# Five regroupings in a graph network on one core, with a counting row in PSUM

### What is the reference?

```python
# relational convolution
Hr = einsum('ni,rio->nro', feat, einsum('rb,bio->rio', w_comp, weight))
out = relu(segment_sum(Hr[src, etypes] * norm, dst) + feat @ loop_weight + h_bias)

# one of five convolution layers; the last one's output is added to x
agg = segment_sum(x[src], dst) / maximum(deg, 1)
out = relu((0.1 * x0 + 0.9 * agg) @ W)

# graph attention (4 heads x 4 experts), then the experts
h = (x @ W_gat).reshape(M, HEADS, NUM_EXPERTS)
e = leaky_relu(a_src[src] + a_dst[dst], 0.2)
ee = exp(e - segment_max(e, dst)[dst])
alpha = ee / (segment_sum(ee, dst)[dst] + 1e-16)
agg = segment_sum(h[src] * alpha[:, :, None], dst) + b_gat
scores = layernorm(agg).reshape(M, HEADS, NUM_EXPERTS).mean(1)   # top 2, softmax -> g
out = sum_e g[:, e] * (gelu(x @ W1[e] + b1[e]) @ W2[e] + b2[e])
```

### What was edited?

- Empty slots of the tables hold spread row numbers instead of 0.
- The ranks of the second graph's edges are made with a predicated copy, in groups of seven tiles.
- The maximum pass stores whole gathered rows of 26 columns to `ag` (20 before), and they are read back whole.
- In the sums pass VectorE makes a whole iteration's selections in one bf16 operation, two iterations ahead, and GpSimd adds the sums that VectorE added; node values get a second bank.
- The layer norm before the attention takes its statistics at the last layer's end, and its turning and the product with `W_gat` run interleaved in one pass, without the copy between them.
- The layers' selections compare a counting row that lies in PSUM bank 7; products at a layer's end use banks 4 to 6 (4 to 7 before).

```diff
-    ag = dram("ag", (NP // NT * (T2 // RING), RING * C20))
+    ag = dram("ag", (NP // NT * (T2 // RING), RING * C26))
...
-        a_lo = [cut(ringf, 3786 + RING * b, [RING]) for b in range(2)]
+        lo_half = cut(ringf, 1160, [T2], BF16)
+        iota_half = cut(ringf, 1160 + T2 // 2, [P], BF16)
         a_gr = cut(ringf, 0, [2, RING, C26])
-        a_st = cut(ringf, 0, [2, RING, C20])
...
-            with dve.Fori(0, NT, 1) as h:
-                v.tensor_scalar(mask, hi, iota_r[:, col(h)], None, ALU.is_equal)
-                dve.drain()
-                v.tensor_tensor_scan(scan, on, mask, off[:, col(h)], ALU.mult, ALU.add)
-                dve.drain()
-                v.tensor_tensor(scan, scan, mask, ALU.mult)
-                dve.drain()
-                v.tensor_tensor(rank, rank, scan, ALU.add)
+            with dve.Fori(0, NT // SEVEN, 1) as c:
+                v.tensor_scalar(members2[0], hi, iota_r[:, col(c * SEVEN)], None, ALU.is_equal)
+                dve.drain()
+                for i in range(SEVEN):
+                    if i:
+                        v.copy_predicated(rank, members2[(i - 1) % 3], scans2[(i - 1) % 2])
+                    v.tensor_tensor_scan(scans2[i % 2], on, members2[i % 3], off[:, col(c * SEVEN + i)],
+                                         ALU.mult, ALU.add)
+                    if i + 1 < SEVEN:
+                        v.tensor_scalar(members2[(i + 1) % 3], hi, iota_r[:, col(c * SEVEN + i + 1)], None,
+                                        ALU.is_equal)
+                    dve.drain()
+                v.copy_predicated(rank, members2[(SEVEN - 1) % 3], scans2[(SEVEN - 1) % 2])
                 dve.drain()
...
 
             lo = tab[:, bass.ds(it * RING + g * GRP, GRP), word:word + 1].bitcast(F32)
-            nc.vector.tensor_tensor(to[:, g * GRP:g * GRP + GRP, :], bc(iota_r[:, :].unsqueeze(1), [P, GRP, P]),
+            counting = pb[7][:, 0:P] if ph == "gc" else iota_r[:, :]
+            nc.vector.tensor_tensor(to[:, g * GRP:g * GRP + GRP, :], bc(counting.unsqueeze(1), [P, GRP, P]),
                                     bc(lo, [P, GRP, P]), ALU.is_equal).then_inc(S(ph + "_sel"), 1)
...
-                sp.dma_start(ag[bass.ds(it * P, P), :].rearrange("p (s c) -> p s c", c=C20),
-                             a_gr[:, b, :, 0:C20]).then_inc(S(f"ga_st{b}"), 16)
+                sp.dma_start(ag[bass.ds(it * P, P), :].rearrange("p (s c) -> p s c", c=C26),
+                             a_gr[:, b, :, :]).then_inc(S(f"ga_st{b}"), 16)
...
-                sp.dma_start(a_st[:, b, :, :], ag[bass.ds(n * P, P), :].rearrange(
-                    "p (s c) -> p s c", c=C20)).then_inc(S(f"gb_rows{b}"), 16)
+                sp.dma_start(a_gr[:, b, :, :], ag[bass.ds(n * P, P), :].rearrange(
+                    "p (s c) -> p s c", c=C26)).then_inc(S(f"gb_rows{b}"), 16)
...
-            for f, W in ((fill1, W1R), (fill2, W2R)):
+            for f, W, n, row in ((fill1, W1R, FILL, R), (fill2, W2R, FILL2, 1)):
                 fv = f.rearrange("p (t w) -> p t w", w=W)
+                step = row * ((N - n) // P)
+                assert (P - 1) * step + (n - 1) * row < N * row
                 g.memset(f, 0)
                 pool.drain()
+                g.iota(fv[:, :, 0], [[row, n]], base=0, channel_multiplier=step)
                 g.memset(fv[:, :, 1].bitcast(F32), -1.0)
...
-                    pool.wait_ge(S("gb_mm"), n + 1)
-                    pool.nop(nofuse=True)
-                    g.tensor_copy(a_lo[b], tab2[:, bass.ds(n * RING, RING), 1].bitcast(F32))
-                    pool.drain()
-                    for s in range(RING):
-                        ins = g.tensor_scalar(a_sel[b][:, s, :], iota_r[:, :], a_lo[b][:, s:s + 1], None, ALU.is_equal)
-                        if s % GRP == GRP - 1:
-                            ins.then_inc(S("gb_sel"), 1)
+                    hits = nc.values_load_multi_w_load_instructions(
+                        hit2[0:1, bass.ds(n * (RING // 2), RING // 2)], engines=(mybir.EngineType.Pool,),
+                        min_val=0, max_val=NT - 1)[1]
+                    pool.wait_ge(S("gb_part"), n + 1)
+                    for pair in range(RING // 2):
+                        o = node(a_sum, hits[pair])
+                        g.tensor_tensor(o, o, a_parts[b][:, pair, :], ALU.add)
+                        dr = pool.drain()
+                    dr.then_inc(S("gb_sum"), 1)
...
-                a.activation(fin_slots[t % 4], pb[4 + t % 4][:, 0:D], ACT.Relu,
+                a.activation(fin_slots[t % 4], pb[4 + t % 3][:, 0:D], ACT.Relu,
...
-            stage_pass(act, "gt")
...
-            with act.Fori(0, NIT2 - 1, 1) as n:
+            selT(1)
+            with act.Fori(0, NIT2 - 2, 1) as n:
                 weights(n)
-                selT(n + 1)
+                selT(n + 2)
+            weights(NIT2 - 2)
...
-                    if layer or t >= 4:
-                        pe.wait_ge(S("gc_out"), layer * NT + t - 3)
+                    if layer or t >= 3:
+                        pe.wait_ge(S("gc_out"), layer * NT + t - 2)
                     for h in range(2):
-                        m = te_.matmul(pb[4 + t % 4][:, 0:D], agg[:, t, h * P:h * P + P], wl[:, h, :],
+                        m = te_.matmul(pb[4 + t % 3][:, 0:D], agg[:, t, h * P:h * P + P], wl[:, h, :],
...
-            ln_tensor(pe, 3)
             pe.wait_ge(S("w_gat"), 16 * 6)
-            pe.wait_ge(S("ln_xt"), 4 * NT)
-
-            def gt(t, te, slot, first, last):
-                pe.wait_ge(S("st"), t + (6 * NT + 1))
-                if not first:
+
+            def gt(t):
+                pe.wait_ge(S("ln_xt"), 3 * NT + t + 1)
+                if t > 1:
                     pe.wait_ge(S("gt_dve"), t - 1)
-                mm2(pb[slot][:, 0:16], slot, lambda h: a_wg[:, h, :], 16).then_inc(S("gt_mm"), 1)
-            tiles(pe, gt)
+                for h in range(2):
+                    m = te_.matmul(pb[2 + t % 2][:, 0:16], xt[:, t, h, :], a_wg[:, h, :], start=(h == 0), stop=(h == 1))
+                m.then_inc(S("gt_mm"), 1)
+            for t in range(NT):
+                pe.wait_ge(S("ln_normed"), 3 * NT + t + 1)
+                if t > 1:
+                    pe.wait_ge(S("ln_xt"), 3 * NT + t - 1)
+                for h in range(2):
+                    m = te_.transpose(pb[t % 2][:, h * P:h * P + P], xn[:, t % 2, h * P:h * P + P], ident[:, :])
+                m.then_inc(S("ln_turned"), 1)
+                if t:
+                    gt(t - 1)
+            gt(NT - 1)
...
-            def turn(n, b, groups=range(NG)):
-                for g in groups:
-                    pe.wait_ge(S("gb_sel"), n * NG + (g + 1))
+            def turn(n, b):
+                pe.wait_ge(S("gb_sel"), n + 1)
+                for g in range(NG):
                     if g >= 2:
                         pe.wait_ge(S("gb_selT"), n * NG + (g - 1))
                     for c in range(GRP):
@@ -1468,11 +1494,11 @@
                                           a_sel[b][:, g * GRP + c, :], a_ident)
                     m.then_inc(S("gb_tp"), 1)
 
-            def node_values(n, hits):
+            def node_values(n, b, hits):
                 for s in range(RING):
                     if s % GRP == 0:
                         pe.wait_ge(S("gb_selT"), n * NG + (s // GRP + 1))
-                    m = te_.matmul(pb[2][:, s * 24:s * 24 + 24], a_selT[:, s, :], node(a_am3, hits[s // 2]),
+                    m = te_.matmul(pb[2 + 3 * b][:, s * 24:s * 24 + 24], a_selT[:, s, :], node(a_am3, hits[s // 2]),
                                    start=True, stop=True)
                 m.then_inc(S("gb_eg"), 1)
 
@@ -1488,23 +1514,22 @@
                                    start=(s % 2 == 0), stop=(s % 2 == 1))
                 m.then_inc(S("gb_mm"), 1)
 
-            def step(n, b):
-                hits = pe_hits(n + 1)
-                turn(n + 1, 1 - b, range(NG // 2))
-                weighted(n, b)
-                turn(n + 1, 1 - b, range(NG // 2, NG))
-                node_values(n + 1, hits)
             pe.wait_ge(S("ga_red"), NIT2 * RING + 4)
             pe.sem_inc(S("gb_mm"), 2)
             pe.wait_ge(S("self_z"), 1)
-            turn(0, 0)
-            node_values(0, pe_hits(0))
+            for b in range(2):
+                turn(b, b)
+                node_values(b, b, pe_hits(b))
             with pe.Fori(0, NIT2 // 2 - 1, 1) as q:
-                step(q * 2, 0)
-                step(q * 2 + 1, 1)
-            step(NIT2 - 2, 0)
+                for b in range(2):
+                    n = q * 2 + b
+                    hits = pe_hits(n + 2)
+                    weighted(n, b)
+                    turn(n + 2, b)
+                    pe.wait_ge(S("gb_z"), n + 1)
+                    node_values(n + 2, b, hits)
+            weighted(NIT2 - 2, 0)
...
+                if layer == LAYERS - 1 and whole(k):
+                    dve.drain()
+                    for t in whole(k):
```

(139 more changed lines are left out.)

### What did one profiled run look like?

One profiled execution on the slowest core, in us unless ns is written; L12 is line 12 of the kernel. 1 busy time (PEld: TensorE's weight loads), 2 busy tenths in 40 slices (PEclk: granted clock), 3 DMA queues, 4 the chain that ended last, 5 costly groups with the idle time before them and its releaser, 6 DMA issues.

```text
span 11942.8 us, 154685 instructions
## 1 busy us (share of the span) xinstructions
PE 7037.2 (59%) x32485; PEld 5234.4 (44%) x32486; DVE 5680.4 (48%) x12576; ACT 2166.2 (18%) x6442; POOL 8477.5 (71%) x9148
## 2 busy tenths in 40 slices
PE   0830555686876656556655665665656899864331
PEld 0310333453435555555555555555555455432221
DVE  8453444333154444444444444444445555534556
ACT  0310333211251001000100010000001455432111
POOL 5777777777777776777677767776775677645884
PEclk9965787677897688777777776678677899976555
DMA  1310333300102334333433343343333344586002
GB/s 40 121 57 1 98 103 103 68 8 1 27 1 74 102 103 111 103 102 103 111 102 103 102 110 102 103 110 103 102 102 84 33 38 38 31 24 59 13 14 74
DMA packets 619338, 861.86 MB, mean 72 GB/s; under 512 B 321772, under 2 KB 450904, under 8 KB 612696
## 3 DMA queue, kind: packets, MB, share of 16 engines
q0 software_dynamic: 333248, 671.98, 26.6%
q1 hardware_dynamic: 285976, 188.63, 5.9%
HBM read 727.66 MB, written 132.38 MB: 72 GB/s over the span
## 4 chain that ended last, share of the span: by engine, by line
POOL 38%; issue 26%; PE 16%; DMA 7%; DVE 7%; DVEq 3%; ACT 1%; SPq 1%; POOLq 0%; ACTq 0%
POOL ring L625 24%; POOL bins L563 7%; POOL ring L876 7%; PE pb L1143 4%; PE pb L1353 3%; PE pb L1177 2%; DMA ye<-xn 2%; PE pb L1273 2%; PE pb L1264 1%; DVEq L1549 1%; DVE ring L1943 1%; PE pb L1364 1%; DMA ring<-rows,idx 1%; DMA ring<-featA,idx 1%; SPq L771 1%
## 5 line engine op out<-in xcount | busy, mean ns | idle before, releaser
L1353 PE MATMUL pb<-sel,ring 128*128 128x128 f32 x16640 | 3079.8, 361 | 2141.6 <-issue 1665.0
L1353 PEld LDWEIGHTS pb<-sel,ring 128*128 128x128 f32 x16640 | 2857.9, 267 | 2371.4 <-issue 1852.7
L625 POOL DMA_INDIRECT ring<-featA,idx x2496 | 2434.0, 975 | 858.7 <-issue 750.3
L1816 DVE TENSOR_TENSOR big<-big,pb 128x256 f32 x4160 | 1752.1, 421 | 2707.3 <-PE pb L1353 1849.7
L625 POOL DMA_INDIRECT ring<-featB,idx x1664 | 1620.3, 974 | 585.5 <-issue 496.9
L876 POOL DMA_INDIRECT ring<-rows,idx x1120 | 1058.1, 945 | 673.8 <-ACT idx L1041 337.4
L563 POOL DMA_INDIRECT bins<-pay x1024 | 1004.1, 981 | 372.4 <-issue 372.4
L993 ACT COPY idx<-tab 128x4 int32 (+1 forms) x1040 | 201.9, 195 | 4956.0 <-PE pb L1353 4955.9
L563 POOL DMA_INDIRECT bins<-big x782 | 832.2, 1064 | 367.3 <-issue 290.4
L1884 DVE TENSOR_REDUCE ring<-pb 128x4 f32<-128x512 f32 x1120 | 704.8, 683 | 711.4 <-PE pb L1405 678.6
L641 DVE TENSOR_TENSOR sel<-iota_r,tab 128x512 f32<-128x512 f32 x1252 | 871.1, 696 | 312.2 <-issue 304.7
(11 more groups left out here) (384 smaller groups left out, 7459.2 us busy)
## 6 DMA issues: line engine op xcount, KB each, us to landing
hr<-big SPq DMA_DIRECT2D x49, 1024.0 KB, 3.9
ring<-featA,idx POOLq DMA_INDIRECT x2496
ring<-featB,idx POOLq DMA_INDIRECT x1664
ye<-xn SPq DMA_DIRECT2D x196, 128.0 KB
big<-ye SPq DMA_DIRECT2D x196, 128.0 KB, 3.0
ring<-rows,idx POOLq DMA_INDIRECT x1120
bins<-pay POOLq DMA_INDIRECT x1024
ring<-hr,idx POOLq DMA_INDIRECT x832, 2.8
```

What stands on the lines that cost most here:

```text
L625: nc.gpsimd.indirect_dma_start(dst_of(s), None, table, bass.IndirectOffsetOnAxis(ap=idx[:, s, :], axis=0)).then_inc(S(f"{ph}_got{g}"), 16)
L1353: m = te_.matmul(sums(s)[:, h * P:h * P + P], ring[:, s, h * P:h * P + P], sel[:, s, :], start=True, stop=True)
L1816: v.tensor_tensor(o, o, sums(s), ALU.add)
```

### How long did it take before?

| | before |
|---|---|
| time, median of 3 (us) | 11908.6 (11899.67 to 11914.92) |
| profiled execution (us) | 11944.75, span 11942.8 |
| busy: PE, DVE, ACT, POOL | 59%, 48%, 18%, 71% |
| chain that ended last | POOL 38%, issue 26%, PE 16%, DMA 7%, DVE 7% |
| gathers in the layers (line 625): featA / featB | x2496, 2434.0 busy, 858.7 idle / x1664, 1620.3 busy, 585.5 idle |
| first scatter (line 563, bins<-big) | x782, 832.2 busy, 367.3 idle |
| selections of the 832-group loops (line 641) | x1252, 871.1 busy, 696 ns each |

### What was expected?

It took GpSimd's selections to bound the sums pass, same-row empty slots the maximum pass's end, and late stores the layers' ends. Savings of 210 + 220 + 100 + 50 + 20 = 600 us gave 11,310 us, between 11,090 and 11,470.

### What happened to the run time?

Run time went down by 5.0%.

| | before | after |
|---|---|---|
| time, median of 4 (us) | 11908.89 (11899.67 to 11914.92) | 11310.24 (11299.29 to 11312.25) |
| ratio, 95% interval | | 0.9496 (0.948 to 0.9513) |
| profiled execution (us) | 11944.75 | 11299.29 |

The account below looks back on a forecast made before the run.

Parts of the forecast that it names:

- the sums pass: Sums pass: moving selections to VectorE cuts an iteration from 12.3 to about 9.3 us; seventy iterations save 210 us.
- the turning: Before the attention: interleaving the last turning with the 16-column products, with statistics moved forward, saves about 50 us.
- the counting row: Layers: the row in PSUM acts on VectorE, which waits there; 20 us if it frees GpSimd a little.
- the empty slots: Spread rows save 220 us at the maximum pass's end and 100 us at four layer boundaries, 25 us each.
- The wide store: Maximum pass, store to `ag`: goes the same way as spread rows, but TensorE and GpSimd hold the first part; no term.
- GpSimd sets the pace: Sums pass before: GpSimd's 16 selections of 644 ns fill 10.3 of an iteration's 12.3 us and bound it.
- The strongest case for a slower kernel: Layers: selections reading PSUM stretch gathers from 1.32 to 1.53 us, 870 us over 4160, about 12,180 us; chance of slower 0.03.
- Three banks: Products at a layer's end: using three banks costs nothing visible; no term in the sum.

### Why the total was right and its parts were not

The prediction was 11,310 us and the kernel took 11,310.24, against 11,908.89 before. That the two meet within 1 us is luck: the sums pass and the turning together gave 75 to 95 us less than their terms, the counting row 85 more and the empty slots some 20 more. The main cause of the measured outcome is in how rows are fetched and selected. The spread empty slots (the unused places of the edge tables) are worth 263 us: without them the changed kernel takes 11573.37 us. The counting row in PSUM is worth 105: without it 11415.66. Together these are 368 of the 599 us saved, and both are shown by runs. For the rest there are only the traces: 159 us in the sums pass (888.0 against 728.6; by an estimate from the medians some 20 of them belong to the one execution of before that was profiled), 24 at the turning before the attention, and 86 that the wider store brings as long as the slots are not spread (point 2).

1. *Empty slots, right in kind.* The prediction read 17 iterations of 33.6 us with the DMA engines at 86% and 23 GB/s as empty slots that all fetch row 0, and forecast 220 us in the maximum pass and 100 us at the layers' ends. By the traces the pass lost 231 us, and its last iterations take 19.9 us. With the slots back at row 0 the layers grew by 112 us and the pass by 145. The inputs agree: 52.25 of the 70 iterations hold edges, and the others are empty.
2. *The wide store, half right.* It had no term in the sum. With the rows spread that holds: the narrow store gives 11312.42 us. While the slots fetch row 0 it does not: an iteration takes 28.0 us with the wide store (the changed kernel with the slots put back) and 33.6 with the narrow one (the kernel before). So the 231 us of the maximum pass divide by the order in which the two are made: 145 to the slots and 86 to the store if the store is widened first, all to the slots if they are spread first.
3. *The sums pass, wrong cause and too large.* The step that failed is "GpSimd sets the pace", concluded from its being busy for 10.3 of 12.3 us. With half of its selections left out of the kernel before, an iteration still took 11.8 us; with half of VectorE's additions left out it took 10.7. VectorE's sequence of messages, register loads and additions set the pace; GpSimd was the second limit, close below, for with those additions left out its selections make up 82.5% of the chain of waits. By this the change helps because it takes the additions and their register loads from VectorE, though no run moves them alone. It was to save 210 us at 9.3 us an iteration; the traces show 159 us (some 140 by the estimate) at 9.9 us an iteration (680.8 us for 69). In the new iteration the selection of 2.29 us, put at 2.4, stands between two products on TensorE, and VectorE waits 1.9 us for an exponential that ScalarE does behind the copies of the turning.
4. *The counting row, mis-sized by a factor of five.* It was put at 20 us, if it freed GpSimd a little; it is worth 105. A gather that begins while VectorE compares two operands from SBUF is held up: with the row put back, the 513 gathers that did so are together 109 us longer, and the other 3647 less than 1 us. The strongest case for a slower kernel, that reading PSUM would stretch the gathers, had the sign the wrong way: a selection takes 691 ns with the row in PSUM and 698 with it in SBUF, and the gathers take 946 ns on the mean against 971 and 974 (from the two tables) with the row put back. The median gather was 947 ns before and 946 after; the mean of 975 hid those that began inside a selection. The Trainium skill, page SBUF — State Buffer, section Who interferes with whom, says that "a DVE instruction with two SBUF inputs contends with a GpSimd instruction that reads SBUF", and that one with at most one, outside the 2-port perf modes, does not. The trace agrees, with a gather of 1.42 us inside a selection from SBUF and 0.94 inside one from PSUM. The same section of the Trainium skill also reports that `tensor_tensor` did not stall a DMA, with a reason that it marks as inferred; here it holds up gathers that GpSimd issues, and the measurement decides.
5. *The interleaved turning, too large.* Put at 50 us, it is 24 by the traces. A tile now takes 1.17 us, as each product waits for the turning and the copy of its own tile; before, turning and product were separate streams of 0.74 and 0.86 us a tile. No run separated it.
6. *Three banks, and the ranks.* Neither had a term in the sum, and no run changed either alone. The chain after shows the products back to back, 3.46 us for 16 as with four banks. The stretch in which the ranks are made shows no gain beyond its spread from trace to trace.

### What carries over to other kernels?

Where GpSimd issues the gathers that bound a stage, look at what VectorE does while they begin: here an operation with two SBUF operands held those that began while it ran, and one operand moved to an idle PSUM bank removed that (105 us for 4160 gathers). Spread the indices of padding over the table rather than pointing them all at one row (263 us here). An engine that is busy for 10.3 of an iteration's 12.3 us need not set its pace; follow the chain of waits in that stretch before putting a price on moving work.

### What did the runs show of the hardware?

Gathers whose 128 indices are all the same row are slow in a way that bytes do not show: an iteration with 16 of them took 28.0 us with the DMA engines 91% busy at 29 GB/s, and 19.9 us at 20% and 40 GB/s with spread rows, where TensorE and not the gathers held it. A packet of such a gather kept an engine for 0.75 us, one with spread rows for 0.07. Stores that share the engines with them are late too: GpSimd waited 42 instead of 15 us for them at a layer's end. A quarter of equal indices does not show so: the kernel cuts sources beyond the last node to that node, which by the inputs makes some 30 of the 128 indices of a full group the same row, and in the changed kernel packets there take 0.08 us (12.3% of 16 engines, 26655 packets from 9400 to 10440 us).

The hold between VectorE and GpSimd is not limited to gathers. In the kernel before, VectorE's additions of the sums pass, with both operands in SBUF, took 304 ns on the mean beside GpSimd's selections and 232 with half of these left out. In the sums pass of the changed kernel, whose bf16 selection reads both operands from SBUF, one of GpSimd's eight additions of an iteration, 0.22 us by itself, stretches to the selection's end, here from its timeline:

```profile
10800.53 0.22 POOL L907 TENSOR_TENSOR ring<-ring,tab 128x20 f32 x1 [0.23 <-issue]
10800.66 2.29 DVE L1957 TENSOR_TENSOR sel<-ring 128x2048 bf16<-128x2048 bf16 x1 [1.23 <-PE pb L1513]
10800.98 2.05 POOL L907 TENSOR_TENSOR ring<-ring,tab 128x20 f32 x1 [0.23 <-issue]
```

It costs nothing there, since GpSimd waits for VectorE afterwards.
